# Token ranks from half the comparisons with column sums on TensorE, and batch 1's row work placed between batch 0's scan steps

## The diff under test

Four things change. First, the ranks: a block's scores are compared only with its own and the later blocks. The comparison's result is kept in 16 bits; its row sums count the smaller tokens, and its column sums, taken on TensorE with a vector of ones into one PSUM bank, tell the later blocks how many earlier tokens are not smaller. All indices are ready together, released by one semaphore, and five more groups of ranks stand in front of step 0. Second, step 1 runs on every engine in a new order: batch 1's front without the scan's sums, then mix with batch 0's softplus and sums in its first slots and the scan steps two slots later, with batch 1's projection, transposes, row copies and scatters in a function `fill` between them; the second head's output products come into mix too. Batch 1's scan, in step 2, likewise has its softplus and sums in mix and not in front, its first head two slots later. C of batch 0 is repeated in the space of gt and rt. Third, in every scan the link products stand at the head of step 1, ahead of the products with C, where they stood at the end of step 2. Fourth, the splits of the two later weights move, on VectorE to fin of step 1, and GpSimd normalises batch 0 before it gathers for it.

```diff
@@ tiles
-        o_cmp = x1[:, 0, :]
-        cnt = gt[:, 0, 0:3 * NH * G].rearrange("p (a h g) -> p a h g", a=3, h=NH)
+        smaller = x1[:, 0:NH, :].rearrange("p a n -> p (a n)").bitcast(F16).rearrange("p (r n) -> p r n", r=4)
+        tied = rt[:, 1, P:2 * P]
...
@@ order of the steps, all engines
+                if isinstance(i, int) and i == 1:
+
+                    front(1, None, None)
+                    mix(2, 0, None)
+                    tail(2, None, 0, None)
+                    fin(2, 1, 0, None)
+                    return
...
+        def alone(b):
+
+            return isinstance(b, int) and b in (0, NB - 1)
+
+        def shifted(b):
+
+            return isinstance(b, int) and b in (0, 1, NB - 1)
+
+        def mixer(scan_step, mixing, late, fill, stats=None):
 
             def mix(a0, b, c):
                 for n in range(NN):
-                    shift = 2 if last_batch(b) and n == 0 else 0
+                    shift = 2 if shifted(b) and n == 0 else 0
                     for slot in range(2 * KT):
                         if b is not None:
                             if shift and slot in (1, 2):
                                 late(b, slot - 1)
                             if slot - shift in STEP_AT:
                                 scan_step(b, n, STEP_AT[slot - shift])
-                            elif slot == (2 * KT - 1 if shift else LAST_SLOT) and (n == 0 or last_batch(b)):
+                            elif slot == (2 * KT - 1 if shift else LAST_SLOT) and (n == 0 or alone(b)):
                                 scan_step(b, n, LAST_STEP)
+                        if isinstance(b, int) and b == 0:
+                            fill(n, slot)
...
@@ SyncE
-                if a is not None and not (isinstance(a, int) and a == NB - 1):
+                if a is not None and not (isinstance(a, int) and a in (1, NB - 1)):
                     load_xa(a + 1)
...
             def mix(a0, b, c):
+                if isinstance(b, int) and b == 0:
+                    for h in range(NH):
+                        store_c(b, h)
+                    sp.wait_ge(s_idx, 1)
+                    repeat_c(b, 0)
+                    for m in range(KT):
+                        load_x1(b, m)
+                    load_xa(2)
...
 
                 sp.wait_ge(s_scat, (b + 1) * SCAT)
                 for h in range(NH):
+                    after(sp, s_yst[h], b * 16)
...
+            def c_rep_of(b):
+                return gr if isinstance(b, int) and b == 0 else c_rep
...
@@ TensorE
+            def count(first, last):
+
+                pe.wait_ge(s_ones, 1)
+                if first == 0:
+                    pe.wait_ge(s_vzero, 1)
+                    nc.tensor.matmul(b_ps[0][:, 0:NH * G], ident, vt[:, 0, 0:NH * G], start=True, stop=False)
+                for r in range(first, last):
+                    g, h = r // NH, r % NH
+                    if g == G - 1:
+                        return
+                    pe.wait_ge(s_cmp, r + 1)
+                    for gp in range(g + 1, G):
+                        mm = nc.tensor.matmul(b_ps[0][:, h * G + gp:h * G + gp + 1], smaller[:, r % 4, gp * P:(gp + 1) * P],
+                                              ones16[:, 0:1], start=False, stop=r == NH * (G - 1) - 1 and gp == G - 1)
+                    mm.then_inc(s_csum, 1)
...
+            def transpose_rows(a, q):
+                for g in (2 * q, 2 * q + 1):
+                    use = A_TR + g
+                    after(pe, *a_free(a, use))
+                    for kt in range(KT):
+                        mm = nc.tensor.transpose(a_ps[use % A_BANKS][:, kt * P:(kt + 1) * P], xf[:, kt, g * P:(g + 1) * P], ident)
+                    mm.then_inc(a_ready, 1)
+
+            def fill(n, slot):
+                if n == 0 and slot == 0:
+                    project_dbc(1)
+                elif n == 0 and slot == 3:
+                    pe.wait_ge(*a_done(1, A_DBCT))
+                    transpose_dbc(1)
+                elif n == 0 and slot >= 4:
+                    transpose_rows(1, slot - 4)
...
+                    count(2, 5)
...
+                    count(5, 9)
...
@@ ScalarE
+            def copy_dbc(a):
+                act.wait_ge(a_ready, a * A_USES + A_DBCT + 1)
+                nc.scalar.activation(dbc_t[:, :], a_ps[A_DBCT % A_BANKS][0:P // 2 + NH * NDBC, :],
+                                     ACT.Copy).then_inc(a_out[A_DBCT % A_BANKS], 1)
+
+            def rows_of(a, q):
+                for g in (2 * q, 2 * q + 1):
+                    use = A_TR + g
+                    act.wait_ge(a_ready, a * A_USES + use + 1)
+                    nc.scalar.activation(xtok[:, g, :, 0:DH], a_ps[use % A_BANKS][:, :].rearrange("p (h d) -> p h d", h=NH),
+                                         ACT.Copy).then_inc(a_out[use % A_BANKS], 1)
+
+            def fill(n, slot):
+                if n == 0 and slot == 0:
+                    copy_dbc(1)
+                elif n == 0 and slot >= 4:
+                    if slot == 4:
+                        act.wait_ge(s_scat, SCAT)
+                    rows_of(1, slot - 4)
+                elif n == 1 and slot == 1:
+                    split_weights(1)
+                elif n == 1 and slot == 3:
+                    split_weights(2)
...
@@ VectorE
             def token_ranks(first, last):
 
                 dve.wait_ge(s_sall, 16)
-                for gh in range(first, last):
-                    h, g = gh % NH, gh // NH
+                for r in range(first, last):
+                    h, g = r % NH, r // NH
+                    if r >= 4:
+                        dve.wait_ge(s_csum, r - 3)
                     own = score[:, h, g:g + 1]
-                    if g:
-                        step(V.tensor_scalar(o_cmp[:, 0:g * P], score_all[:, h, 0:g * P], own, 0.0, ALU.is_le, ALU.add,
-                                             accum_out=cnt[:, 0, h, g:g + 1]))
-                    else:
-                        step(V.memset(cnt[:, 0, h, 0:1], 0.0))
-                    step(V.tensor_scalar(o_cmp[:, g * P:N], score_all[:, h, g * P:N], own, 0.0, ALU.is_lt, ALU.add,
-                                         accum_out=cnt[:, 1, h, g:g + 1]))
-                    step(V.scalar_tensor_tensor(o_cmp[:, 0:P], score_all[:, h, g * P:(g + 1) * P], own, tie,
-                                                ALU.is_equal, ALU.mult, accum_out=cnt[:, 2, h, g:g + 1]))
-                    if gh % (2 * NH) == 2 * NH - 1:
-                        token_rows(g // 2)
-
-            def token_rows(pair):
-
-                gs = slice(2 * pair, 2 * pair + 2)
-                step(V.tensor_tensor(cnt[:, 0, :, gs], cnt[:, 0, :, gs], cnt[:, 1, :, gs], ALU.add))
-                step(V.tensor_tensor(cnt[:, 0, :, gs], cnt[:, 0, :, gs], cnt[:, 2, :, gs], ALU.add))
-                step(V.tensor_scalar(cnt[:, 0, 1, gs], cnt[:, 0, 1, gs], float(ZROWS), None, ALU.add))
-                V.tensor_copy(idx_c[:, :].rearrange("p (h g) -> p h g", h=NH)[:, :, gs], cnt[:, 0, :, gs])
-                V.tensor_copy(idx_a[:, :].rearrange("p (h g) -> p h g", h=NH)[:, :, gs], cnt[:, 0, :, gs]).then_inc(s_idx, 1)
+                    V.tensor_scalar(smaller[:, r % 4, g * P:N], score_all[:, h, g * P:N], own, 0.0, ALU.is_lt, ALU.add,
+                                    accum_out=cnt[:, 0, h, g:g + 1]).then_inc(s_cmp, 1)
+                    step(V.scalar_tensor_tensor(tied, score_all[:, h, g * P:(g + 1) * P], own, tie,
+                                                ALU.is_equal, ALU.mult, accum_out=cnt[:, 1, h, g:g + 1]))
+
+            def token_rows():
+
+                dve.wait_ge(s_cmp, NH * G)
+                step(V.tensor_tensor(cnt[:, 0, :, :], cnt[:, 0, :, :], cnt[:, 1, :, :], ALU.add))
+                dve.wait_ge(s_csum, NH * (G - 1))
+                step(V.tensor_tensor(cnt[:, 0, :, 1:G], cnt[:, 0, :, 1:G],
+                                     b_ps[0][:, 0:NH * G].rearrange("p (h g) -> p h g", h=NH)[:, :, 1:G], ALU.subtract))
+                step(V.tensor_tensor(cnt[:, 0, :, :].rearrange("p h g -> p (h g)"), cnt[:, 0, :, :].rearrange("p h g -> p (h g)"),
+                                     row_base, ALU.add))
+                V.tensor_copy(idx_c[:, :], cnt[:, 0, :, :].rearrange("p h g -> p (h g)"))
+                V.tensor_copy(idx_a[:, :], cnt[:, 0, :, :].rearrange("p h g -> p (h g)")).then_inc(s_idx, 1)
...
-                        token_ranks(m, m + 1)
+                        token_ranks(m + 1, m + 2 if m < KT - 1 else 9)
...
                 elif step == 1:
+                    dve.wait_ge(p_out, p_scan(b) + P_USES)
+                    after(dve, b_ready, (hb - 1) * B_USES + B_H + 1)
+                    for a, (j0, j1, mask) in enumerate(((0, 0, 0), (0, 1, 1), (1, 1, 0))):
+                        V.tensor_tensor(link_t[:, a, :, :, :],
+                                        link[:, h, j0, j1 * CJ:(j1 + 1) * CJ].rearrange("p (g c) -> p g c", g=GJ).unsqueeze(2).broadcast_to((P, GJ, S, CT)),
```

(77 more changed lines are left out.)

45 lines of the change are left out of this document (23 added, 22 removed).

## The computation

```python
xz = silu(einsum('oc,bchw->bohw', in_proj_w, gn(x)) + in_proj_b)    # 1536 channels
x_ssm, res, gate = split(xz, 3)
xf = silu(depthwise_conv3(x_ssm over tokens) + dw_b)
# per head: score of each token from its position, rank = place in argsort(score)
w = (a * z + b) / (c * z + d + 1e-06);  score = real(w) + 1.3 * imag(w)
perm = argsort(score)                                               # (2 heads, 1024)
x_h, dt, B_t, C_t = gather(xf and dbc projections, perm);  dt = softplus(dt)
y_h = selective_scan(x_h, dt, A, B_t, C_t) + D * x_h                # 8 states
y = gather(y_h, argsort(perm)) * silu(gate) + res
x = x + silu(einsum(out_proj_w, y) + out_proj_b)
x = x + einsum(weight, gn(x)) + bias
```

## Where the time went without the edit

| what | value |
|---|---|
| median of three runs | 1505.11 us (1502.96 to 1506.11) |
| the profiled execution, its own time | 1498.8 us |
| its span | 1497.0 us |
| TensorE busy | 1243.2 us (83%) |
| VectorE busy | 822.0 us (55%) |
| ScalarE busy | 715.3 us (48%) |
| GpSimd busy | 421.7 us (28%) |
| TensorE's matmuls busy, in tenths, 40 slices of 37.4 us | 1754475899899998899989998889989888996997 |
| granted TensorE clock, in tenths, same slices | 9966688999999999999999999999999998997998 |
| TensorE busy in the first 340 us | 208.41 us |

### Profiler output for the unedited kernel

How to read it: one execution, slowest core, us unless ns; L and a number is a source line. 1 busy time by engine, 2 the same in 40 slices (tenths; PEclk the granted TensorE clock), 3 DMA queues, 4 the chain that set the end, 5 groups by cost and what they waited for, 6 DMA issues and landing times. The chain is left out here.

```text
span 1497.0 us, 15958 instructions
## 1 busy us (share of the span) xinstructions
PE 1243.2 (83%) x5395; PEld 628.8 (42%) x5395; DVE 822.0 (55%) x1238; ACT 715.3 (48%) x978; POOL 421.7 (28%) x450
## 2 busy tenths in 40 slices
PE   1754475899999898899989998989889988896997
PEld 0322242455445354445445453545345443452443
DVE  5885755556573756556563646555563543454233
ACT  3343344544673376355653377246553464325224
POOL 0050155202712072204720082205520162005200
PEclk9966688999999999999999999999999998997998
DMA  6114227200841046201831065202731073101002
GB/s 246 58 61 146 56 91 227 57 28 19 274 111 56 1 158 216 74 11 64 281 71 41 0 206 167 84 0 83 263 77 38 8 247 94 55 28 56 29 0 85
DMA packets 83168, 144.80 MB, mean 97 GB/s; under 512 B 25504, under 2 KB 58288, under 8 KB 80944
## 3 DMA queue, kind: packets, MB, share of 16 engines
q1 hardware_dynamic: 69392, 109.45, 23.3%
q0 software_dynamic: 12288, 34.68, 7.0%
q10 hardware_dynamic: 1440, 0.05, 0.1%
HBM read 92.18 MB, written 51.98 MB: 96 GB/s over the span
## 5 line engine op out<-in xcount | busy, mean ns | idle before, releaser
L750 PE MATMUL c_ps<-u_xs,out_w 128*128 128x512 f32 x512 | 229.9, 604 | 7.5 <-DVE u_xs L1410 7.5
L594 PE MATMUL c_ps<-xn,in_w 128*128 128x512 f16 x448 | 173.2, 387 | 25.0 <-ACT gt L966 23.2
L595 PE MATMUL c_ps<-xn,in_w 128*128 128x512 f16 x448 | 173.3, 387 | 0.0
L596 PE MATMUL c_ps<-xn,in_w 128*128 128x512 f16 x448 | 173.1, 386 | 0.0
L985 ACT ACTIVATE rt<-c_ps,out_b 128x512 f32<-128x512 f32 x64 | 44.0, 687 | 243.2 <-PE c_ps L750 243.2
L1599 POOL DMA_INDIRECT rows<-rows_sb,idx_a x128 | 145.0, 1133 | 33.6 <-issue 28.9
L594 PE MATMUL a_ps<-decay,in_w 128*128 128x512 f16 x256 | 104.7, 409 | 59.7 <-ACT u_xs L900 43.7
L750 PEld LDWEIGHTS c_ps<-u_xs,out_w 128*128 128x128 f32 x512 | 98.8, 195 | 125.0 <-issue 113.6
L1539 POOL DMA_INDIRECT yg<-y_rows,idx_c x128 | 138.9, 1085 | 37.8 <-issue 37.2
L1567 POOL TENSOR_TENSOR w_own<-w_end,cst 128x256 f32<-128x256 f32 x16 | 13.4, 840 | 425.1 <-DVE w_end L1347 425.1
L1518 POOL TENSOR_TENSOR rs<-gv,cst 128x4 f32<-128x4 f32 (+1 forms) x11 | 15.0, 1364 | 389.7 <-DVE gv L1206 389.7
(11 more groups left out here) (215 smaller groups left out, 2352.9 us busy)
## 6 DMA issues: line engine op xcount, KB each, us to landing
xp<-rows SPq DMA_DIRECT2D x16, 1092.0 KB, 7.3
xa<-in_x SPq DMA_DIRECT2D x8, 2048.0 KB, 10.6
rows_sb<-c_rows SPq DMA_DIRECT2D x64, 256.0 KB, 4.5
y_rows<-xp SPq DMA_DIRECT2D x16, 1024.0 KB, 4.6
x<-in_x SPq DMA_DIRECT2D x28, 512.0 KB, 5.0
out<-x SPq DMA_DIRECT2D x28, 512.0 KB, 3.0
xn<-in_in_w SPq DMA_DIRECT2D x1, 2048.0 KB, 7.6
rows<-rows_sb,idx_a POOLq DMA_INDIRECT x128
```

The lines of the kernel that those rows point to most:

```text
L594: nc.tensor.matmul(out, w[:, 0, kt, cols], hi[kt], start=kt == 0, stop=False)
L595: nc.tensor.matmul(out, w[:, 0, kt, cols], lo[kt], start=False, stop=False)
L596: mm = nc.tensor.matmul(out, w[:, 1, kt, cols], hi[kt], start=False, stop=kt == KT - 1)
L750: mm = nc.tensor.matmul(c_ps[c_bank(c, use)][:, :], out_w[:, kt, m * P:(m + 1) * P], u[:, kt, :], start=kt == 0, stop=kt == KT - 1)
```

## On the chip

New time over old: 0.9867, so faster.

The changed kernel took 1485.11 us, the median of four runs (1478.21 to 1486.60), against 1504.03 us (1500.89 to 1506.11) for the kernel before beside it: a ratio of 0.9867, 95% interval 0.9830 to 0.9904, some 19 us faster. The forecast was 1470 us with a range of 1455 to 1488.

The account below looks back on a forecast made before the run. The prediction took a head chain over VectorE, scatters and queue to bound the first 260 us, TensorE the rest. Savings of 6, 15 and 18 us sum to 39; 4 return, leaving 35: 1470 us, range 1455 to 1488.

Parts of the forecast that it names:

- the loop's time is set by TensorE's own work, which the change leaves alone: From about 290 us on, TensorE is near 90% busy in every slice and its own work, unchanged, sets the time.
- The strongest counter-case named in the forecast: Saturated loop: early link products make VectorE wait for ScalarE, 3 us in 16 scans, 48 us, 1518 us; slower: chance 0.04.
- what the head saves should reach the end almost whole: Savings in the first 260 us, where TensorE starves, were to carry through to the kernel's end; 35 us.
- Ranks: Head: fourteen comparison passes dropped, 10.4 us; indices about 15 us earlier, rows of batch 0 perhaps 3 us earlier.
- Scan start: Head, behind batch 1's convolution: the scan starts near 133 us and not 139.2, 6 us saved.
- Scan section: From the scan's start to the low halves of batch 2: 60 us instead of 75, 15 us saved.
- The wait for GpSimd: VectorE's wait of 20.4 us while GpSimd was still scattering and gathering: 18 us of it goes.

## Afterwards

### Why the range held and the reasons did not

The forecast was 35 us of gain from a new order in the head, and a loop that the change leaves alone. Measured were 19 us. Of these 12 to 16 us hang on the place of the link products, which works in all sixteen scans and which the forecast had counted for the head alone.

**The main cause: the link products ahead of the decay products in every scan.** With these alone added, the kernel before went from 1502.6 to 1490.5 us (ratio 0.9925, 0.9906 to 0.9945); with these alone taken out, the changed kernel went from 1485.1 to 1501.1 us, a ratio of 0.9990 to the kernel before. The link products feed three pairs of state products on TensorE. When they come last, TensorE stands 0.7 to 2.7 us for them, then does the state products, then the output projection of another batch. When they come first, the state products are done while VectorE is still summing, and the output projection waits for its own input alone. From the start of VectorE's sum over states to the output projection's first product it took 7.80 us as a mean with the links late and 6.50 us with them early, in ten scans of the loop; those five steps took 839.2 and 827.7 us. Putting the link products in between, behind the decay products but ahead of the sum over states, gave 1480.9 us: what counts is that they come ahead of the sum, not the 0.7 us that they cost. The gain is not the loop's alone. In the profiled executions the early link products, added to the kernel before, brought 11.2 us up to the last residual addition, 5.9 of them by the end of step 2 and 3.4 in the five steps behind it; taken out of the changed kernel they cost 21.2 us, 7.5 of them by the end of step 2 and 11.6 in the five steps.

**In the loop the gain comes through the granted clock, as far as the traces show.** In the five steps TensorE's 3363 products were busy 761.6 us with the links late and 744.5 us with them early, 17.1 us less, while the time in which it was not busy rose from 77.6 to 83.2 us. The mean granted clock rose from 0.96 to 0.98; by windows of 2 us, TensorE ran at 1.2 GHz for some 72 us with the links late and 34 us with them early, which at half speed is worth up to 19 us (an estimate from these two figures). The stretch from the sum to the output projection took 7.0 to 7.2 us where the clock stayed at 1.00 (2.4 GHz) and 8.5 us where it fell to 0.50 (1.2 GHz) around the wait for the link products, so of the 1.3 us that it lost some 0.6 are the order and 0.7 the clock. The Trainium skill, "TensorE: Matmul & The Clock Gate", section "HAM oscillation — how this bites in real kernels", describes a matmul kernel whose wait lets the clock fall in every round, so that each next burst starts at the half clock; the trace agrees for the waits of 2.4 to 2.7 us ahead of the state products, with a fall during or within 1.3 us behind each of the seven in the five steps, while behind a wait of 2.77 us ahead of the output projection the clock stayed at 1.00 in the changed kernel's scan. In the kernel with the link products in the middle it did fall behind a wait of 2.80 us at that place. Why it falls less often with the links early is thus not settled here, and as no run held the clock, that it carries the gain is read from traces and not shown by an experiment.

**Step that failed: "the loop's time is set by TensorE's own work, which the change leaves alone".** TensorE was busy nine tenths there, but its work had a wait for VectorE in it twice in each step and took longer at the lower clock; moving the link products changed both. They had been counted for the head only, where they were worth 6.2 us up to the first gate product. The strongest counter-case named in the forecast, that they would make the loop slower by making VectorE wait for ScalarE, had the wrong sign: no wait of VectorE ahead of the link products shows in the loop, which became faster.

**The other step that failed: "what the head saves should reach the end almost whole".** With the link products late, the new order of the head was 17.7 us ahead of the kernel before at the first gate product (246.7 against 264.4 us), 4.1 us ahead at the end of step 2, and 1.5 us in the medians.

**Ranks: right in the work, nothing in time.** The comparisons' second pass went, and the indices came 17.6 us earlier (15 had been forecast). With the new ranks alone the kernel took 1504.8 against 1502.6 us (ratio 1.0018, 0.9992 to 1.0044). The scatters had before run between the rank groups; now they run in one row, from 86.2 to 115.2 us, where 21 us had been allowed, and the rows of batch 0 came 4.5 us later in the changed kernel, not 3 us earlier. With the new ranks alone the row of scatters ended at 111.2 us and the rows came only 0.4 us later. In the changed kernel five of the sixteen took 1.7 to 2.0 us, while VectorE worked on low halves or on batch 1's convolution, against 0.96 to 0.99 us for those that ran while it stood. The Trainium skill, "GPSIMD Engine Reference", section "Specifications", states that GpSimd shares its SBUF interfaces with VectorE, with contention when a VectorE instruction has two inputs in SBUF; the trace agrees with a scatter of 1.95 us while VectorE's two-input subtraction ran, but no run here tells it from other causes.

**Scan start: right.** 133.4 us against 139.2, 5.8 us, where 6 had been forecast.

**Scan section: mis-sized.** It was to shrink from 75 to 60 us, partly since a weight split of 4.5 us leaves the chain. Up to the start of batch 2's low halves, as the forecast counted, it went from 74.9 to 68.6 us, 6.3 and not 15; up to their end it took 78.7 us after 79.5, since a split of 4.48 us now stands among them and one of 2.35 us right behind. With the second head's output products moved back to the tail, VectorE entered the next step at 212.1 us instead of 214.4; with both splits cut to a sliver on top of that, at 204.7 us. So the splits had only been moved. Batch 2's statistics stand behind the skip additions, but with those moved the section still ended only 2.3 us earlier, since the skip additions then stood ahead of the low halves.

**The wait for GpSimd: right as a wait, wrong as a price.** It fell from 20.4 to 1.6 us (18 us had been forecast to go), and the first gate product came 21.5 us earlier. Yet with the gathers put ahead of the normalisation again, a wait of 11.7 us came back, the first gate product came 5.2 us later, and the kernel took 1486.1 us, 1 us more. The gathers were done sooner in that order, which may have given a part back.

**Left out: what step 2 takes back.** The change also moves batch 1's scan sums out of the front of step 2, and two slots later its scan steps. Undone alone this gave 1472.4 us (ratio to before 0.9807, 0.9770 to 0.9843); at the end of step 2 that kernel is 8.6 us ahead of the changed one, with the same first gate product. Over the stretch between the two points TensorE's mean granted clock was 0.98 in that kernel and 0.92 in the changed one, so the loss is work in the full stage and clock together, in shares that are not known. The forecast passed over this part, and it is the largest single loss that a run shows: 12.7 us in the medians.

So everything but the link products, ranks, order and splits together, accounts for 1.5 us without the early link products (1502.6 to 1501.1, within the interval) and 5.4 us on top of them (1490.5 to 1485.1); the link products for 12 to 16 us. The forecast's range held by luck: a gain that it had not seen stood in for one that it had put too large.

### What to carry to other kernels

A stage where the bottleneck engine is nine tenths busy can still have a chain in its last tenth: look up what each of its recurring waits is for and what clock was granted around it, and put the small products that feed it ahead of the long ones on the feeding engine, in every iteration, before reordering a head that runs once. A lead at the entrance of the first full stage is no gain until it is read again at that stage's end. An earlier input brought nothing here, as the scatters behind it became one row of 24 to 29 us where they had run between the pieces of the work ahead.

### What the hardware showed that was not expected

TensorE's wait for its main releaser in the loop rose (21.4 us for the link products with these late, 26.9 us for the residual with them early), and so did all the time in which it was not busy (77.6 to 83.2 us), while the loop became faster, as the same products took 744.5 us instead of 761.6. Behind a wait of 2.73 us the granted clock fell to 0.50 in one place, and stayed at 1.00 behind one of 2.77 us in another. An indirect scatter took 0.96 to 0.99 us on GpSimd where VectorE stood and up to 1.99 us beside VectorE's instructions.
